# 128- and 64-row products in a mixing stage, its loop reordered at three places

### What is the reference?

```python
h = concat(conv(x) + pos, txt)                 # 64 x 48 x 192, C = 192, H = 768
z = layernorm(h)
# block 1: channel mixing with a two-way decaying scan
n = ln(z, ln1_w, ln1_b);  k = n @ Wk_a.T;  v = n @ Wv_a.T;  sr = sigmoid(n @ Wr_a.T)
z = z + sr * bi_wkv(decay / T, first / T, k, v) @ Wo_a.T     # forward and backward scans over the tokens
n = ln(z, ln2_w, ln2_b)
h = h + z + sigmoid(n @ Wr_f.T) * (square(relu(n @ Wk_f.T)) @ Wv_f.T)
# block 2: a feed-forward with masked weights W0, W1
h = h + gelu(layernorm(h) @ W0.T + b0) @ W1.T + b1
h = h + quantized_attention(layernorm(h))
h = h + mixture_of_experts(h)
```

### What does the change do?

Channels now lie as 128 rows and 64 rows. A product over 192 channels is one matmul of all 128 partitions and one of 64, and the 64-row ones alternate between partitions 0 to 63 and 64 to 127. Transposes put out 128 columns of channels, with 64 channels twice. `ffn_up` and `mix_up` first do their six 128-row products, then their six 64-row ones, and only the latter signal; two waits inside their loops move ahead of them. The first half of `ffn_down` moves ahead of the mixing transposes. In `part` and `attention` the order is new. GpSimd's `EV` product also waits for the third apply of the mixing norm. At the start the weights arrive in more transfers (six in place of one for Wk_f, for example), and VectorE has five more small copies and a few more for the masks.

```diff
         hx = sb("hx1", [P, 3, C])
-        hT = low(HC, [2, GT])
-        hT2 = sb("hT2", [HC, 2, GT])
-        xf = sb("xf", [HC, 2, GT])
+        hT = low(P, [2, GT])
+        hT2 = sb("hT2", [P, 2, GT])
+        xf = sb("xf", [P, 2, GT])
...
+        def rest(odd):
+
+            return slice(0, 64) if odd else slice(64, P)
+
+        def wide(w, odd):
+
+            return w[:, 0:HID].rearrange("p (k e n) -> p k e n", e=2, n=P)[:, :, odd, :]
+
+        def narrow(w, odd):
+
+            return w[rest(odd), HID:HID + HID // 2].rearrange("p (k n) -> p k n", n=P)
+
...
@@ -424,6 +457,8 @@
                         g = i + 1
                         gp.wait_ge(s["e2"], g + 1)
                         gp.wait_ge(s["v_in"], g * 2 + 2)
+                        if 0 <= i:
+                            gp.wait_ge(s["norm2"], i * 3 + 3)
                         gp.tensor_tensor(out=flat(EV[:, :, :]), in0=flat(E2[:, :, :]), in1=flat(VV[:, :, :]),
                                          op=ALU.mult).then_inc(s["ev"], 1)
@@ -462,9 +497,18 @@
                 def turn(src, dst, turned):
                     for c in range(2):
                         for j in range(3):
-                            mm = pe.transpose(dst[0:HC, c, j * P:(j + 1) * P], src[:, j, c * HC:(c + 1) * HC],
-                                              ident[:, :])
+                            mm = pe.transpose(dst[:, c, j * P:(j + 1) * P], src[:, j, c * 64:c * 64 + P], ident[:, :])
                     mm.then_inc(s[turned], 1)
+
+                def expansion(bank, w, x, done):
+
+                    for m in range(HCH):
+                        pe.matmul(bank(m), w[:, m * P:(m + 1) * P], x[:, m % 2, :],
+                                  start=True, stop=False, skip_group_check=True)
+                    for m in range(HCH):
+                        r = rest(m % 2)
+                        pe.matmul(bank(m), w[r, HID + m // 2 * P:HID + (m // 2 + 1) * P], x[r, 1 - m % 2, :],
+                                  start=False, stop=True, skip_group_check=True).then_inc(s[done], 1)
 
                 def embed(g):
...
@@ -473,23 +517,30 @@
                                        start=k == 0, stop=k == KC - 1, skip_group_check=True)
                     mm.then_inc(s["embedded"], 1)
 
-                def part(w, ps):
-
-                    r = rows(ps)
-                    for c in range(2):
-                        pe.matmul(r[:, 0:GB, 0:T], wkvr[:, c, w, 0:P], hT[:, c, :], start=c == 0, stop=c == 1)
-                    for half in range(2):
-                        tok = slice(half * GT // 2, (half + 1) * GT // 2)
-                        for c in range(2):
-                            mm = pe.matmul(r[64 * half:64 * half + 64, GB:ROWS, 0:T], wkvr[:, c, w, P:C],
-                                           hT[:, c, tok], start=c == 0, stop=c == 1)
-                    mm.then_inc(s["kvr"], 1)
-
                 def first_turn(g):
                     pe.wait_ge(s["norm1"], g * 3 + 3)
                     if 0 <= g - 2:
                         pe.wait_ge(s["relu0"], (g - 2) * HCH + 2)
                     turn(hn, first_slot(g), "turned1")
+
+                def part(w, ps):
+
+                    up, low = rows(ps)[:, 0:GB, 0:T], rows(ps)[:, GB:ROWS, 0:T]
+
+                    def half(h):
+                        return slice(64 * h, 64 * h + 64), slice(h * GT // 2, (h + 1) * GT // 2)
+                    pe.matmul(up, wkvr[:, 0, w, 0:P], hT[:, 0, :], start=True, stop=False, skip_group_check=True)
+                    for h in range(2):
+                        r, tok = half(h)
+                        pe.matmul(low[r], wkvr[:, 1, w, P:C], hT[:, 1, tok], start=True, stop=False,
+                                  skip_group_check=True)
+                    r, tok = half(0)
+                    pe.matmul(low[r], wkvr[0:64, 0, w, P:C], hT[0:64, 0, tok], start=False, stop=True,
+                              skip_group_check=True)
+                    pe.matmul(up, wkvr[64:P, 1, w, 0:P], hT[64:P, 1, :], start=False, stop=True, skip_group_check=True)
+                    r, tok = half(1)
+                    pe.matmul(low[r], wkvr[0:64, 0, w, P:C], hT[0:64, 0, tok], start=False, stop=True,
+                              skip_group_check=True).then_inc(s["kvr"], 1)
...
@@ -505,22 +556,22 @@
 
                     pe.wait_ge(s["y"], g * 2 + 2)
                     if g == 0:
-                        pe.wait_ge(s["mix_w"], 64)
-                    for j, (Y, r0, nr) in enumerate(((YP, 0, 8), (YX, 0, 4), (YX, 4, 4))):
-                        Y = Y[:, :, :]
-                        up = Y[:, r0:r0 + nr, :].rearrange("p r t -> p (r t)")
-                        low = Y[:, GB:ROWS, :].rearrange("p r t -> p (r t)")
-                        o = slot(ATTN)[:, j // 2, (j % 2) * 256:(j % 2) * 256 + C]
-                        pe.matmul(o, up, wo[:, 0, :], start=True, stop=False,
+                        pe.wait_ge(s["mix_w"], 16 * 9)
+                    def to(j):
+                        return slot(ATTN)[:, j // 2, (j % 2) * 256:(j % 2) * 256 + C]
+
+                    def flow(Y, r0, r1):
+                        return Y[:, r0:r1, :].rearrange("p r t -> p (r t)")
+
+                    for j, (Y, r0, r1) in enumerate(((YP, 0, 8), (YX, 0, 4), (YX, 4, 8))):
+                        pe.matmul(to(j), flow(Y, r0, r1), wo[:, 0, :], start=j != 1, stop=False, skip_group_check=True)
+                    for j in (1, 2):
+                        r = slice(64 * (j - 1), 64 * j)
+                        pe.matmul(to(j), flow(YX, GB, ROWS)[r, :], wo[r, 1, :], start=False, stop=True,
                                   skip_group_check=True)
-                        if j == 0:
-                            for q in (0, 64):
-                                mm = pe.matmul(o[q:q + 64, :], low[q:q + 64, :], wo[q:q + 64, 1, :],
-                                               start=False, stop=True, skip_group_check=True)
-                        else:
-                            q = 64 * (j - 1)
-                            mm = pe.matmul(o, low[q:q + 64, :], wo[q:q + 64, 1, :],
-                                           start=False, stop=True, skip_group_check=True)
+                    for r in (slice(0, 64), slice(64, P)):
+                        mm = pe.matmul(to(0)[r, :], flow(YP, GB, ROWS)[r, :], wo[r, 1, :], start=False, stop=True,
+                                       skip_group_check=True)
                     mm.then_inc(s["attn"], 1)
 
                 def ffn_turn(g):
@@ -530,32 +581,29 @@
                 def ffn_up(g):
                     pe.wait_ge(s["xf"], g * 2 + 2)
                     if g == 0:
-                        pe.wait_ge(s["w0_ready"], 3)
+                        pe.wait_ge(s["w0_ready"], 5)
                     if g < EARLY:
                         pe.wait_ge(s["r_in"], g + 3)
                         pe.wait_ge(s["v_in"], (g + 3) * 2)
                     elif g == EARLY:
                         pe.wait_ge(s["gate"], NG)
-                    for m in range(HCH):
-                        if g == EARLY and m == 4:
-                            pe.wait_ge(s["h1"], NG)
-                        for c in range(2):
-                            mm = pe.matmul(slot(opened(g)[m // 2])[:, m % 2, 0:GT], w0[:, c, m * P:(m + 1) * P],
-                                           xf[:, c, :], start=c == 0, stop=c == 1)
-                        mm.then_inc(s["upf"], 1)
-
-                def ffn_down(g):
-                    if g == 0:
+                    if g == EARLY:
+                        pe.wait_ge(s["h1"], NG)
+                    expansion(lambda m: slot(opened(g)[m // 2])[:, m % 2, 0:GT], w0, xf, "upf")
+
+                def ffn_down(g, slices=range(HCH)):
+                    if g == 0 and 0 in slices:
                         pe.wait_ge(s["w1_ready"], 3 * HCH)
                     if g == END:
                         pe.wait_ge(s["h2"], END)
-                    for m in range(HCH):
+                    for m in slices:
                         pe.wait_ge(s["gelu"], g * HCH + max(m + 1, 2))
                         for j in range(3):
                             mm = pe.matmul(slot(CLOSE)[:, j // 2, (j % 2) * 256:(j % 2) * 256 + C],
                                            gl[:, m, j * P:(j + 1) * P], w1[:, m, :],
                                            start=m == 0 and j != 1, stop=m == HCH - 1, skip_group_check=True)
-                    mm.then_inc(s["downf"], 1)
+                    if HCH - 1 in slices:
+                        mm.then_inc(s["downf"], 1)
 
@@ -567,13 +615,9 @@
                         pe.wait_ge(s["r_in"], 2)
                     if g == END:
                         pe.wait_ge(s["qk_in"], 4)
-                    for m in range(HCH):
-                        if g == END and m == 2:
-                            pe.wait_ge(s["xf"], EARLY * 2 + 2)
-                        for c in range(2):
```

(100 more changed lines are left out.)

### What does the profiler show before the change?

One profiled execution on the slowest core, in us unless ns is written; L12 is line 12 of the kernel. 1 busy time (PEld: TensorE's weight loads), 2 busy tenths in 40 slices (PEclk: granted clock), 3 DMA queues, 4 the chain that ended last, 5 costly groups with the idle time before them and its releaser, 6 DMA issues. The chain is left out here.

```text
span 954.0 us, 14471 instructions
## 1 busy us (share of the span) xinstructions
PE 728.4 (76%) x5189; PEld 559.8 (59%) x5190; DVE 657.8 (69%) x1182; ACT 455.9 (48%) x767; POOL 270.4 (28%) x224
## 2 busy tenths in 40 slices
PE   4949999999999999999455227621691699999990
PEld 3426676777677586775244116300491599999980
DVE  6899989998989894245676999788719422222225
ACT  2424545556565635335787938772530222223223
POOL 2313233240505130000003820000200366666650
PEclk8567999999999999999755555555555699999995
DMA  7200000000000000000000000000480011111117
GB/s 221 56 25 1 26 0 26 1 26 1 26 1 1 1 0 1 1 1 1 1 1 2 1 0 2 1 1 0 104 268 1 29 61 62 61 62 61 55 36 297
DMA packets 17636, 36.28 MB, mean 38 GB/s; under 512 B 4879, under 2 KB 11799, under 8 KB 17456
## 3 DMA queue, kind: packets, MB, share of 16 engines
q1 hardware_dynamic: 12304, 25.45, 8.6%
q0 software_dynamic: 5280, 10.14, 3.6%
HBM read 26.14 MB, written 10.13 MB: 38 GB/s over the span
## 5 line engine op out<-in xcount | busy, mean ns | idle before, releaser
L2242 ACT ACTIVATE xT<-PS 128x256 f32<-128x256 f32 x55 | 21.1, 384 | 155.2 <-PE PS L2188 155.2
L2215 PE MATMUL PS<-W,hT 128*128 x440 | 80.6, 327 | 0.0
L2291 DVE COPY yb<-PS 128x192 f32<-128x192 f32 x55 | 19.6, 357 | 87.8 <-PE PS L2215 87.8
L2171 POOL DMA_INDIRECT y_rows<-yb,rows_to x55 | 64.4, 1170 | 50.6 <-DVE yb L2291 35.4
L401 POOL TENSOR_TENSOR rs<-vp,neghalf 128x3 f32<-128x3 f32 x16 | 19.5, 1217 | 203.7 <-DVE vp L904 196.8
L2215 PEld LDWEIGHTS PS<-W,hT 128*128 128x128 f32 x440 | 70.2, 190 | 0.1
L574 PE MATMUL PS<-hT,wkf 96*128 96x384 f32 x192 | 66.8, 507 | 1.3 <-ACT hT L785 1.3
L2165 POOL DMA_INDIRECT xb<-x_rows,rows_from x55 | 53.9, 980 | 40.8 <-POOLq L1842 24.4
L1255 POOL TENSOR_TENSOR LA<-LA,rm 112x1152 f32<-112x1152 f32 x16 | 33.8, 2119 | 106.1 <-DVE rm L1482 106.1
L543 PE MATMUL PS<-xf,w 96*128 96x384 f32 x192 | 63.9, 489 | 0.0
L2281 DVE COPY Wb<-W 128x768 f32 x55 | 30.9, 561 | 42.4 <-issue 25.3
(11 more groups left out here) (359 smaller groups left out, 1788.8 us busy)
## 6 DMA issues: line engine op xcount, KB each, us to landing
yk<-y_rows SPq DMA_DIRECT2D x8, 576.0 KB, 7.4
W<-in_w SPq DMA_DIRECT2D x1, 3072.0 KB, 20.9
LA<-in_patches SPq DMA_DIRECT2D x7, 384.0 KB, 3.1
x_rows<-X SPq DMA_DIRECT2D x4, 576.0 KB, 19.3
out_dram<-H SPq DMA_DIRECT2D x4, 576.0 KB, 4.1
hc<-in_text SPq DMA_DIRECT2D x8, 192.0 KB, 2.3
W<-in_w SPq DMA_DIRECT2D x2, 768.0 KB, 9.9
W<-in_w SPq DMA_DIRECT2D x2, 512.0 KB, 13.9
```

What stands on the lines that cost most here:

```text
L2171: gp.indirect_dma_start(Y_rows, bass.IndirectOffsetOnAxis(blocks["to"][:, b:b + 1], 0), yb[:, b % 2, :], None, bounds_check=2 * B * T - 1, ...
L2215: mm = pe.matmul(PS[:, 6 + par, 0:C], hT[:, par, m * P:(m + 1) * P], W2[:, bass.ds(e * 4 + m, 1), :].rearrange("p a n -> p (a n)"), start= ...
```

### What were the times without the change?

| | before |
|---|---|
| median of 3 runs | 955.64 us |
| the profiled execution / its span | 955.82 / 954.0 us |
| steady turn of the loop (start of L946 to its next start: 230.37, 273.76, 317.15 us) | 43.39 us |
| busy in 200 to 250 us: PE / DVE / ACT / POOL | 49.91 / 45.18 / 30.13 / 16.38 us |
| granted TensorE clock, 100 to 450 us | 1.00 |
| busy in 400 to 450 us: PE / DVE | 50.00 / 23.94 us |

### Faster or slower?

Slower: a run takes 1.1% more time than it did.

The changed kernel takes 965.87 us (median of 4 runs, 964.17 to 967.44), the kernel before 956.21 us beside it. The ratio is 1.0106, with a 95% interval of 1.009 to 1.0123: slower by about 1%.

The account below looks back on a forecast made before the run. TensorE and a second loop through VectorE, GpSimd and ScalarE were taken to bound each 43 us turn, so steady turns stay; last turn (about 3 us) and tail (about 5), less some 3 for waits, give 949 us, range 936 to 960.

Parts of the forecast that it names:

- Faster keys shorten it by about 0.4 us: In the loop through VectorE, GpSimd and ScalarE that closes in the same 43 us, a faster keys product saves about 0.4 us.
- the 5 us of TensorE work that I had forecast a turn to lose: In a turn of 43.39 us, two expansions, keys, gates and attention together lose some 5 us of TensorE work.
- That an expansion falls from 7.9 to about 6.3 us: An expansion of 24 TensorE instructions falls from 7.9 us to about 12 x (0.33 + 0.19) = 6.3.
- That the steady turn has a second limit beside TensorE: A second loop through VectorE, GpSimd's inverses, ScalarE's norms, squared ReLUs and keys closes in the same 43 us; faster expansions only wait there.
- The steady turns stay about as they are: Steady loop turns keep about their 43.39 us, despite some 5 us less TensorE work.
- That the hold gives back what it frees: Holding `EV` back frees the mixing norm, some 1.7 us, but `EV` ends about 2 us after the scan of sums; the value scan waits.
- The gain behind the steady turns, 3 us in the last turn and 5 in the tail, less 3 for the moved waits: Last loop turn, without norms of group i+2, gains about 3 us; tail's three expansions about 5; two moved waits cost some 3.
- The way to the other side, gaps that lower the clock, 966 us: TensorE gaps lower the loop's granted clock, each turn grows by 2 us, time 966 us; slower overall was given 0.16.

### Why was the prediction wrong?

The forecast was 949 us, in a range of 936 to 960; it came to 965.87 us, slower by 1.06% than the kernel before, which took 956.21 beside it. The stretches of the two profiled executions say where the difference lies. The change was forecast to leave the time up to the loop's last turn about as it was; that part got 10.7 us longer. It was forecast to gain 5 us in the last turn and in the tail, the work behind the loop; they gained 0.1 us. (Those 5 us give 950.6; the forecast of 949 holds 1.6 us for which it names no term.)

**The main cause of the loss.** TensorE's saved time was worth nothing in a steady turn, because a turn of the loop also closes through VectorE, GpSimd and ScalarE, and on that path the change made two things longer: the keys product, and the hold, GpSimd's new wait that keeps the value product back until the mixing norm is done. With the old keys, values and receptance and without the hold, and with all the rest of the change kept, a turn at full clock took 43.40 us with TensorE busy for 39.44 us; the kernel before took 43.39 us with TensorE busy for 43.34. In the kernel before the two loops closed at the same moment, with next to no slack in either. The fourth squared ReLU, for which the mixing contraction waits, ended at 264.12 us, and the contraction started at 264.18 us, right behind TensorE's work before it:

```profile
263.60 0.52 ACT L805 ACTIVATE kf<-kf 128x384 f32<-128x384 f32 x1
...
264.18 6.12 PE L594 MATMUL PS<-wvf,kf 128*128 128x192 f32 x36
```

Of the two things, the old keys, values and receptance put back alone gave 960.98 us (1.0068 times the kernel before), and the hold taken away alone gave 962.88 (1.0081), against 965.87 with both (1.0106). The steady turn shows both at full clock: 0.77 us for the keys and 0.52 us for the hold, of 1.30.

**"Faster keys shorten it by about 0.4 us": this step failed.** In a steady turn the keys product went from 2.20 to 2.99 us, so the path got 0.77 us longer where I had it 0.4 shorter, and 1.4 us longer ahead of VectorE's first prefix scan, with which the loop begins and where the granted clock is 0.50. With the values and receptance, built alike, it also took back 2.4 of the 5 us of TensorE work that I had forecast a turn to lose; 1.50 us were left. I took the price of a 64-row product, 0.19 us an instruction, from products in which neighbours have the same shape and alternate between the two halves of the rows, and used it for a chain of 64x64, 64x128 and 64x64 products. Those took 0.47, 0.84 and 0.47 us one after the other. With two 64x64 ones placed side by side on different rows, four instructions took the 0.47 us that two had taken. That run changed the order and the rows together, and no run tells the two apart; but the 128x64 products ahead of them, alike and on the same rows, also took 0.47 us for four instructions. The Trainium skill says in TensorEngine Tiling (Array Packing), section Key Properties, that changing the tiling mode, and not just the tile, drains TensorE; these times fit that, and no run here tests it alone.

**That an expansion falls from 7.9 to about 6.3 us: right.** It took 6.3 us. The sum used 0.33 us for an instruction of 128 rows where the forecast had just read 0.35, which gives 6.5; measured were 0.34 for 128 rows and 0.18 for 64.

**That the steady turn has a second limit beside TensorE: right.** The path was said to run from VectorE through GpSimd's inverses, ScalarE's norms, the squared ReLUs and the keys to the next scan. With the keys and the hold put back, taking ScalarE's wait for GpSimd's inverses out of the turn (with scales of other groups) brought a turn at full clock from 43.40 to 42.24 us with the same matmuls. "The steady turns stay about as they are" was still wrong, by 1.3 us: 0.77 for the keys where the sum had -0.4, and 0.52 for the hold where it had about 0.3.

**That the hold gives back what it frees: right for the wait, but not all of the cost.** The hold was to free the mixing norm, some 1.7 us, and to make the value scan wait some 2 us. The norm took 0.96 us in place of 2.82, 1.86 less, and VectorE waited 2.09 us. Not forecast was that the value scan itself then took 3.70 us in place of 2.57. In the balance GpSimd's inverses came 0.52 us later in the turn, and without the hold the steady turn fell by 0.52 us, from 44.69 to 44.17. Left out were the first two turns, which together fell by 2.5 us when the hold was taken away.

**The gain behind the steady turns, 3 us in the last turn and 5 in the tail, less 3 for the moved waits: this step failed too.** It was 0.1 us: 95.33 us from the loop's last prefix scan on, before 95.41. Up to the first query product the last turn gained 0.3 us, and the tail lost 0.3. In the last turn TensorE waited 2.50 us ahead of the gates for VectorE's feed-forward sum, a third limit that the forecast has no term for, and behind that wait the gates took 2.05 us in place of the 1.24 of a steady turn, at a granted clock of 0.54. In the tail it waited 1.05, 0.62, 1.73 and 0.88 us, 4.3 us in all: 2.8 at the two moved waits, priced at some 3, and 1.5 for the ReLUs and GELUs that now get their inputs later, priced at nothing. That eats most of the 5 us. Lines of the changed kernel's timeline, with the wait in brackets:

```profile
357.43 2.05 PE L630 MATMUL PS<-wrf,hT 128*128 128x192 f32 x6 [2.50 <-DVE H L1072]
...
380.10 4.11 PE L506 MATMUL PS<-hT,wkf 128*128 128x384 f32 x12 [1.05 <-ACT xf L843]
388.98 6.12 PE L644 MATMUL PS<-wvf,kf 128*128 128x192 f32 x36 [0.62 <-ACT kf L857]
396.83 4.11 PE L506 MATMUL PS<-xf,w 128*128 128x384 f32 x12 [1.73 <-DVE H L984]
416.62 0.85 PE L659 MATMUL PS<-ident,cw 128*128 128x128 f32 x6 [0.88 <-ACT gl L848]
```

**The way to the other side, gaps that lower the clock, 966 us: the number came out by luck, the mechanism only in part.** It had each turn grow by 2 us through the clock alone. In the changed kernel four of the five turns from 103 us on have full clock, with a gap of 1.44 us on TensorE ahead of the gates in a steady turn; its slower keys, values and receptance keep that gap small. So most of its loss is not the clock's. The clock takes its share as soon as they are mended: with the keys and the hold put back the gap is 2.54 us, the mean granted clock was 0.92 to 0.96 in four of five turns (0.50, that is 1.2 GHz, behind the gap in the one turn read in detail), and the kernel took 959.63 us, 1.0047 times the kernel before. With 2 us of useless products ahead of that gap, 0.60 us of it were left, the granted clock was 1.00 (2.4 GHz) in all five turns, and the kernel took 956.32 us, 1.0009 times (0.9996 to 1.0022). So the keys, the hold and the clock make up the loss within that interval, though their shares don't simply add: removing the keys' cost opens the gap in which the clock falls.

### What carries over to other kernels?

When an engine is busy all the time, look for a second loop that closes in the same period before pricing its relief: follow the turn from the same instruction to its next start through every engine, and see whether the links without idle time already add up to the period. Price a small matmul from a row in which its neighbours have the same shapes, order and rows as in the change. And where TensorE is relieved beyond what the turn can use, the idle time can have a price of its own, the clock; here 2 us of useless products a turn were cheaper than the gap that they filled, 956.32 us against 959.63.

### What did the runs show of the hardware that was not expected?

- GpSimd and VectorE keep each other out by who comes first, in both directions within one turn. A GpSimd product that came 0.25 us behind a scan made hardly any headway until the scan ended (4.41 us for 2.26), which was forecast; that a scan which came 0.07 us behind a GpSimd product lost 1.1 us itself (3.70 for 2.57) was not. The Trainium skill, SBUF — State Buffer, section "SBUF: two separate sides", calls the pair of ports that the two share an exclusive lock, held for a whole instruction by the one that starts first, when VectorE's instruction has two SBUF inputs and GpSimd's reads SBUF, as here; the trace agrees, with these numbers.
- A gap of 2.54 us on TensorE is not always followed by half clock: of two turns with the same gap in the same place, one kept 2.4 GHz (gates 1.24 us) and the next fell to 1.2 GHz (gates 2.29 us). One turn that keeps or loses the clock says little; the mean over the turns says more.
